# Mixture-of-experts rows scattered into the output tensor itself instead of into a scratch tensor

**Profiler page.** One profiled execution on the slowest core, in us unless ns is written; L12 is line 12 of the kernel. 1 busy time (PEld: TensorE's weight loads), 2 busy tenths in 40 slices (PEclk: granted clock), 3 DMA queues, 4 the chain that ended last, 5 costly groups with the idle time before them and its releaser, 6 DMA issues.

```text
span 2521.3 us, 52177 instructions
## 1 busy us (share of the span) xinstructions
PE 2209.7 (88%) x12141; PEld 1789.7 (71%) x12142; DVE 1289.2 (51%) x2312; ACT 1173.2 (47%) x2845; POOL 1489.7 (59%) x1493
## 2 busy tenths in 40 slices
PE   0999996689999899999999986858999999999995
PEld 0677775566666666666666664736999999999995
DVE  8799998566565666656666564452222222222221
ACT  2444442566666666666666664552223323323321
POOL 6766656577777777777777775002445444444542
PEclk9999997799999999999999999557999999999998
DMA  4000002433333333333333359266666566666564
GB/s 144 1 1 1 1 1 76 120 105 105 105 104 106 104 105 105 104 106 104 105 105 104 104 115 83 87 216 203 177 186 182 173 186 185 175 181 187 177 177 137
DMA packets 140354, 299.21 MB, mean 119 GB/s; under 512 B 31650, under 2 KB 81140, under 8 KB 140055
## 3 DMA queue, kind: packets, MB, share of 16 engines
q0 software_dynamic: 72672, 143.45, 23.2%
q1 hardware_dynamic: 67639, 155.29, 19.1%
HBM read 264.21 MB, written 40.84 MB: 121 GB/s over the span
## 4 chain that ended last, share of the span: by engine, by line
PE 62%; DVE 12%; DVEq 9%; issue 7%; POOL 5%; DMA 3%; ACT 0%; SPq 0%; POOLq 0%; ACTq 0%
PE B L1330 20%; PE B L1423 15%; PE B L1432 14%; DVE ACC L538 5%; DVEq L656 3%; POOL BIG L493 3%; DVE BIG L651 3%; DMA BIG<-table,W2A 2%; DVEq L786 2%; PE B L1303 2%; PE B L1392 1%; DVEq L778 1%; PE B L1370 1%; PE B L1235 1%; PE B L1268 1%
## 5 line engine op out<-in xcount | busy, mean ns | idle before, releaser
L493 POOL DMA_INDIRECT BIG<-table,W2A x880 | 832.1, 946 | 290.6 <-issue 231.2
L538 DVE TENSOR_TENSOR ACC<-ACC,B 128x512 f32 x880 | 605.3, 688 | 429.4 <-PE B L1330 323.0
L1330 PE MATMUL B<-BIG,W2A 128*128 128x256 f32 x1760 | 437.8, 390 | 82.5 <-DVE ACC L538 55.3
L1033 ACT ACTIVATE BIG<-B,SMALL 128x128 f32<-128x128 f32 (+1 forms) x889 | 250.4, 387 | 524.4 <-PE B L1423 524.4
L1330 PE MATMUL B<-BIG 128*128 128x256 f32 x1760 | 430.6, 389 | 48.2 <-DVE ACC L538 18.5
L1330 PEld LDWEIGHTS B<-BIG,W2A 128*128 128x128 f32 x1760 | 301.9, 189 | 195.0 <-issue 168.6
L1330 PEld LDWEIGHTS B<-BIG 128*128 128x128 f32 x1760 | 308.2, 190 | 162.4 <-issue 119.8
L1423 PEld LDWEIGHTS B<-BIG,W1A 128*128 128x128 f32 x3360 | 394.3, 193 | 7.9 <-DVE BIG L541 2.6
L1423 PE MATMUL B<-BIG,W1A 128*128 128x128 f32 x3360 | 395.0, 276 | 2.0 <-DVE BIG L541 2.0
L1432 PE MATMUL B<-W2A,BIG 128*128 x1680 | 380.2, 379 | 0.7 <-DVE BIG L538 0.7
L513 POOL DMA_INDIRECT sums<-BIG,SMALL x105 | 170.6, 1625 | 335.9 <-DMA sums<-BIG,SMALL 290.4
(11 more groups left out here) (218 smaller groups left out, 2182.0 us busy)
## 6 DMA issues: line engine op xcount, KB each, us to landing
W1A<-in_w SPq DMA_DIRECT2D x105, 1024.0 KB, 5.1
BIG<-table,W2A POOLq DMA_INDIRECT x880
W2A<-in_w SPq DMA_DIRECT2D x1, 8192.0 KB, 31.3
sums<-ACC SPq DMA_DIRECT2D x1, 6400.0 KB, 22.9
table<-ACC SPq DMA_DIRECT2D x7, 896.0 KB, 7.1
out_dram<-sums SPq DMA_DIRECT2D x1, 6250.0 KB, 22.2
W2A<-in_x SPq DMA_DIRECT2D x1, 6144.0 KB
token_x<-BIG SPq DMA_DIRECT2D x24, 256.0 KB, 2.1
```

What stands on the lines that cost most here:

```text
L493: pool.indirect_dma_start(G[h][:, u, :], None, table, bass.IndirectOffsetOnAxis(ap=dst_T[:, c:c + 1], axis=0)).then_inc(gath[h][u // 2], 16)
L538: return dve.tensor_tensor(o, a, b, op)
L1033: return nc.scalar.activation(o, i, fn, **kw)
L1330: last = mm(B[u][:, k * D:(k + 1) * D], OH[h % 2][:, u, k * P:(k + 1) * P], G[h][:, u, :], start=True, stop=True)
```

**Old kernel.**

| what | value |
|---|---|
| time, median of 3 runs | 2523.36 us (2522.85 to 2523.72) |
| time of the profiled execution | 2523.16 us |
| its span | 2521.3 us |
| TensorE busy | 2209.7 us, 88% of the span |
| VectorE busy | 1289.2 us, 51% |
| GpSimd busy | 1489.7 us, 59% |
| expert tiles in the steady state | one in 7.25 us on TensorE |
| the expert stage's first product starts at | 1727.53 us |
| the final copy is issued at | 2498.64 us |

**Task.**

```python
n_nodes, D, E, H, TOP_K = 6250, 256, 8, 1024, 2
# per node: the two experts with the largest router logits, gates = softmax over those two
# expert e of a normalised row x:  y = gelu(x @ W1[e] + b1[e]) @ W2[e] + b2[e]
out = residual
for k in range(TOP_K):
    out += gate[:, k:k+1] * expert(pick[:, k], xn)
```

**Modification.** The scratch tensor `sums` is gone. The residual is stored straight to `out` (48 whole tiles and the rest of the last one, in two DMAs), and the scattered adds go to `out`. As `out` has no rows behind the last node, unused slots need other targets: they add zero to real rows that no used slot of the same tile holds. For that VectorE finds, for each expert's last tile, which rows its used slots have reached, TensorE counts them (eight matmuls of two columns), and VectorE turns the counts into row numbers. This calculation stands in the programs of VectorE and TensorE between the inputs of tile 1 and the first step of the expert loop. The gate picks get a semaphore of their own, so that their gathers don't wait for the rows. The final copy and its wait are removed.

```diff
--- before.py
+++ after.py
@@ -141,7 +141,6 @@
         chunk_groups = dram("chunk_groups", [CPAD // UNROLL], I32)
         token_x = dram("token_x", [NT * P, D], F32)
 
-        sums = dram("sums", [(NT + 1) * P, D], F32)
         gates = dram("gates", [(PICKS + 1) * P, 1], F32)
         slot_experts = dram("slot_experts", [P], I32)
 
@@ -257,10 +256,15 @@
         pc_tokens = [grid(W1A, R0 + 8 * NE + 1472 * s, 2 * ST, PC, BF16) for s in range(2)]
         slotI, digitI = piece(BIG, 4900, PICKS, I32), piece(BIG, 5000, PICKS, I32)
         slot_at, slot_tile, pick_col = (piece(BIG, 5100 + 50 * k, PICKS, BF16) for k in range(3))
-        row_1, dump_row, dump_pick = piece(BIG, 5250, 1), piece(BIG, 5251, 1), piece(BIG, 5252, 1)
+        row_1, dump_pick = piece(BIG, 5250, 1), piece(BIG, 5252, 1)
         zero_row = BIG[0:1, 5260:5260 + ST].bitcast(BF16)
         row_f, tok_f, unused, unused_at, pick_f = (piece(BIG, 1600 + 110 * k, ST) for k in range(5))
         gates_T = BIG[0:NT, 5376:5376 + TOPK * P]
+        last_of, last_end = grid(W1A, R0, E, ST), piece(W1A, R0 + 840, E)
+        spare_f, slots_1, offset_f = (piece(W1A, R0 + 850 + 110 * k, ST) for k in range(3))
+        offset_of, before_of = piece(W1A, R0 + 1180, E), piece(W1A, R0 + 1190, E)
+        reached = grid(W1A, R0 + 1200, E, P, BF16)
+        ones_2 = piece(W1A, R0 + 1720, 2, BF16)
         slot_token, slot_row, slot_pick = piece(SMALL, 700, ST, I32), piece(SMALL, 0, ST, I32), piece(SMALL, 490, ST, I32)
         slot_eI = piece(BIG, 4690, 1, I32)
 
@@ -320,7 +324,7 @@
         xs_in, xsT_ps, xsT_ready = [sem(f"xs_in{s}") for s in range(4)], sem("xsT_ps"), sem("xsT_ready")
         hid_ps, hid_ready = sem("hid_ps"), sem("hid_ready")
         y_ps, y_free, y_ready, y_sent = sem("y_ps"), sem("y_free"), sem("y_ready"), [sem("y_sent0"), sem("y_sent1")]
-        o_sent = sem("o_sent")
+        spare_ready, spare_ps, picks_known = sem("spare_ready"), sem("spare_ps"), sem("picks_known")
         block = ctx.enter_context(nc.Block())
 
 
@@ -407,7 +411,8 @@
             sp.dma_start(gates[0:PICKS * P, :].rearrange("(c t p) o -> t c (p o)", c=TOPK, t=NT),
                          gates_T.rearrange("t (c p) -> t c p", c=TOPK)).then_inc(gates_out, 16)
             sp.wait_ge(res_ready, 1)
-            sp.dma_start(sums.rearrange("(t p) d -> p t d", p=P), acc).then_inc(sums_set, 16)
+            sp.dma_start(out[0:(NT - 1) * P, :].rearrange("(t p) d -> p t d", p=P), acc[:, 0:NT - 1, :]).then_inc(sums_set, 16)
+            sp.dma_start(out[(NT - 1) * P:N_NODES, :], acc[0:LAST, NT - 1, :]).then_inc(sums_set, 16)
             with sp.Fori(1, ST // 4) as i:
                 for s in range(4):
                     load_w1(i * 4 + s, s)
@@ -415,10 +420,6 @@
 
             sp.wait_ge(y_sent[0], 16 * (ST // 2 + 1))
             sp.wait_ge(y_sent[1], 16 * (ST // 2))
-
-            sp.dma_start(out.rearrange("(p a) d -> p (a d)", p=125), sums[0:N_NODES, :].rearrange("(p a) d -> p (a d)", p=125)
-                         ).then_inc(o_sent, 16)
-            sp.wait_ge(o_sent, 16)
 
 
         @block.gpsimd
@@ -510,18 +511,19 @@
                 pool.wait_ge(y_ready, t + 1)
                 if t >= 1:
                     pool.wait_ge(y_sent[(t - 1) % 2], 16 * ((t + 1) // 2))
-                pool.indirect_dma_start(sums, bass.IndirectOffsetOnAxis(ap=slot_row[:, t:t + 1], axis=0),
+                pool.indirect_dma_start(out, bass.IndirectOffsetOnAxis(ap=slot_row[:, t:t + 1], axis=0),
                                         y_out[t % 2], None, compute_op=ALU.add).then_inc(y_sent[t % 2], 16)
 
             pool.wait_ge(slots_ready, 1)
             for t in range(4):
                 gather_x(t)
-            pool.wait_ge(rows_known, 1)
+            pool.wait_ge(picks_known, 1)
             pool.wait_ge(gates_out, 32)
             for t in range(3):
                 gather_gate(t)
             gather_x(4)
-            pool.wait_ge(sums_set, 16)
+            pool.wait_ge(rows_known, 1)
+            pool.wait_ge(sums_set, 32)
             for t in range(ST):
                 scatter_y(t)
                 if t + 3 < ST:
@@ -929,7 +931,6 @@
                 dve.wait_ge(xs_out[s], 16 * ((NPAIR + 3 - s) // 4))
             ch.add(dve.tensor_copy(pick_col, iota[:, 0:PICKS]))
             ch.add(ts(row_1, pcol, 1.0, ALU.add))
-            ch.add(ts(dump_row, pcol, float(NT * P + 1), ALU.add))
             ch.add(ts(dump_pick, pcol, float(PICKS * P + 1), ALU.add))
             ch.add(dve.memset(zero_row, 0.0))
             ch.sync()
@@ -973,13 +974,10 @@
             ch.link(ts(row_f, tok_f, 0.0, ALU.max))
             ch.link(dve.tensor_copy(slot_token, row_f))
             dve.sem_inc(slots_ready, 1)
-            ch.add(dve.scalar_tensor_tensor(out=tok_f, in0=unused, scalar=dump_row, in1=tok_f, op0=ALU.mult, op1=ALU.add))
             ch.add(dve.scalar_tensor_tensor(out=pick_f, in0=unused, scalar=dump_pick, in1=pick_f, op0=ALU.mult, op1=ALU.add))
             ch.sync()
-            ch.add(dve.tensor_copy(slot_row, tok_f))
-            ch.add(dve.tensor_copy(slot_pick, pick_f))
-            ch.sync()
-            dve.sem_inc(rows_known, 1)
+            ch.link(dve.tensor_copy(slot_pick, pick_f))
+            dve.sem_inc(picks_known, 1)
             dve.wait_ge(gates_T_ps, 1)
             dve.tensor_copy(gates_T, B[6][0:NT, 0:TOPK * P]).then_inc(gates_T_ready, 1)
 
@@ -1016,6 +1014,36 @@
             dve.wait_ge(b2_in, 16)
             inputs(0, 0)
             inputs(1, 1)
+
+            ch.add(dve.scalar_tensor_tensor(out=offset_f, in0=unused, scalar=float(NT * P), in1=row_f, op0=ALU.mult, op1=ALU.add))
+            ch.add(ts(slots_1, iota[:, 0:ST], 1.0, ALU.add))
+            ch.add(ts(last_end, exp_tiles, 0.0, ALU.is_gt))
+            ch.add(dve.memset(ones_2, 1.0))
+            ch.sync()
+            ch.add(ts(offset_f, offset_f, pcol, ALU.subtract))
+            ch.add(tt(last_end, last_end, exp_i, ALU.mult))
+            ch.sync()
+            for e in range(E):
+                ch.add(dve.scalar_tensor_tensor(out=last_of[:, e, :], in0=slots_1, scalar=last_end[:, e:e + 1], in1=offset_f,
+                                                op0=ALU.is_equal, op1=ALU.mult))
+            ch.sync()
+            ch.link(dve.tensor_reduce(offset_of, last_of, axis=AX.X, op=ALU.add))
+            for e in range(E):
+                ch.add(ts(reached[:, e, :], iota, offset_of[:, e:e + 1], ALU.is_ge))
+            ch.sync()
+            dve.sem_inc(spare_ready, 1)
+            dve.wait_ge(spare_ps, 1)
+            ch.link(dve.tensor_copy(before_of, B[5][:, 0:2 * E:2]))
+            for e in range(E):
+                ch.add(ts(last_of[:, e, :], slots_1, last_end[:, e:e + 1], ALU.is_equal, before_of[:, e:e + 1], ALU.mult))
+            ch.sync()
+            ch.link(dve.tensor_reduce(spare_f, last_of.rearrange("p e t -> p t e"), axis=AX.X, op=ALU.add))
+            ch.link(ts(spare_f, spare_f, pcol, ALU.add))
+            ch.link(tt(spare_f, spare_f, unused, ALU.mult))
+            ch.link(tt(spare_f, spare_f, row_f, ALU.add))
+            ch.link(dve.tensor_copy(slot_row, spare_f))
+            dve.sem_inc(rows_known, 1)
+
             for t in range(4):
                 step(t, t)
             with dve.Fori(1, ST // 4 - 1) as i:
@@ -1445,6 +1473,10 @@
             inputs(0, 0)
             first_product(0, 0)
             inputs(1, 1)
+            pe.wait_ge(spare_ready, 1)
+            for e in range(E):
+                last = mm(B[5][:, 2 * e:2 * e + 2], reached[:, e, :], ones_2, start=True, stop=True)
+            last.then_inc(spare_ps, 1)
             step(0, 0)
             with pe.Fori(0, ST // 4 - 1) as i:
                 for u in range(4):
```

**Predicted.** The prediction took TensorE to pace the expert stage and the final copy to end the span. It summed 2523.4 - 22.7 (copy) + 8.0 (pause) + 1.7 (restart) = 2510.4 us, range 2507 to 2514 us, 8 times in 10.

**Outcome.** The edit hardly moved the run time (-0.36%).

The changed kernel took 2515.03 us, the median of seven runs (2512.9 to 2515.61), beside 2523.72 us for the kernel before (2521.35 to 2525.56): a ratio of 0.9964, 95% interval 0.9953 to 0.9976, or 8.7 us less. The range that was forecast ended at 2514 us. The profiled execution was the fastest of the seven, 2512.9 us with a span of 2511.0 us, against 2521.3 us before: 10.3 us less.

The account below looks back on a forecast made before the run.

Parts of the forecast that it names:

- Removing the copy frees the time from its issue to its end, 22.7 us: At the kernel's tail, dropping the final copy issued at 2498.64 us takes 22.7 us off the path, whose span ended at 2521.3.
- The calculation holds TensorE for 8.0 us: At the expert stage's start, TensorE waits before tile 1's product: 7.2 us for the first half plus 0.8 us for tiny matmuls.
- A slower restart of 1.7 us: In tile 1's product after the pause, TensorE restarts slowly: 1.7 us added, as a likely part of 2.75 us.
- The second half of the calculation is hidden: About 5 us of calculation runs beside tile 1's product and tile 0's second product (3.8 + 3.6 us), adding nothing.
- Slower by adds into the output tensor: Rival in the expert loop: scattered adds at 7.5 us per tile add some 26 us, about 2536 us; chance of slower 0.03.

**Why the prediction was wrong.**

**The main cause.** The change is 8.7 us faster (2523.72 to 2515.03 us) because the tail gave 16.7 us and the start of the expert stage took about 8 us back. Leaving out the final copy alone shortened the stretch from the last add to the end from 26.4 to 9.7 us (the kernel took 2505.3 us, 18.2 us less), and adding the row calculation alone made the kernel 8.1 us slower; -16.7 + 8.1 = -8.6 us. The timed intervals of these two runs are 6 to 9 us wide, so the sum fits no more closely than within a few us. The profiled execution of the changed kernel, the fastest of its seven, shows 16.7 us gained at the tail and 6.4 us lost ahead of it, in one trace.

**Removing the copy frees the time from its issue to its end, 22.7 us: this is the step that failed.** The time freed was 16.7 us. The prediction followed the copy's wait only, and took the issue of the copy, just after the last add had landed, for the new end. The copy did have the 22.2 us to landing that the prediction read, though counted from the start of its issue and not, as it said, from the end; the sum doesn't depend on that. But GpSimd's program closes with a DRAIN, an instruction outside the kernel's own work, that ends 7.95 us after its last instruction, and in the kernel before that was at 2504.4 us, hidden by the copy. With the copy gone it ends last: at 2510.8 us, when SyncE had been through since 2505.3 us. When GpSimd was made to wait for the landing of its last adds first, its DRAIN began later, and the span ended 12.2 us after the last add began instead of 9.7 us. The 6.0 us between 22.7 and 16.7 us are what carried the time out of the range, from the 2510.4 us forecast towards 2515.0 us. The row that shows it was in the trace of before, under the line that closes the block, but a DRAIN counts as no busy time and stands on no timeline. The profile's view of waits puts this time down as SyncE's wait for TensorE's sequencer (5.7 us). TensorE's own DRAIN had ended at 2499.9 us, though, and the semaphore events that end the program follow GpSimd's DRAIN at 2510.8 us.

The Trainium skill, "VectorE: DVE Perf Modes", The DRAIN you can't avoid, describes the DRAINs from a kernel's preamble and postamble as about 12 ns on every engine. The trace of the changed kernel agrees for SyncE (13 ns) and VectorE (19 ns). It does not for ScalarE (1394 ns) and TensorE (2717 ns), whose DRAINs end with their engine's last work at 2494.4 and 2499.9 us, nor for GpSimd (9747 ns behind an add, and 7952 ns in the kernel that waited for the landing); the measurement decides. The Trainium skill, "DMA: Bandwidth & Descriptors", SWDGE vs HWDGE vs iDMA, has accumulating DMAs issued from GpSimd only; no run here tried another engine. By that rule the last add stays GpSimd's, and so its closing DRAIN stays behind the last add.

**The calculation holds TensorE for 8.0 us: the place was right, the size too high.** It held it for 5.9 us in the changed kernel's trace. Eight products took 2.0 us where 2.4 was put, eight comparisons 1.66 us for 1.9, the preparation 0.9 us for 1.3, the eight small matmuls delayed the next product by 0.24 us for 0.8. The joins between them took about 0.2 us for 0.5, and the reduction was close, 1.03 us for 1.1.

**A slower restart of 1.7 us: right in kind, somewhat low.** After the pause tile 1's product took 5.91, 6.06 and 6.64 us in three kernels with the calculation in that place, against 3.84 us without it, so 2.1 to 2.8 us more. The granted clock fell from 1.00 (2.4 GHz) to 0.50 (1.2 GHz) while TensorE had no matmuls and rose again only within that product. When the clock rises is not the same from run to run: tile 0's product, whose code no kernel changed, took 5.2 to 6.8 us. So one trace differs from the next: from tile 0's product to tile 2's the kernels with the calculation in that place took 6.7, 7.1 and 8.8 us more than the 15.1 us before, and the timed runs gave 8.1 us for the calculation alone. Pause and restart together were forecast as 9.7 us, 1.6 us too high by the timed runs. By luck that covered a part of the 6.0 us missed at the tail.

**The second half of the calculation is hidden: right.** In the changed kernel it ran from 1740.02 to 1745.16 us beside tile 1's product, and VectorE then still waited 1.32 us for TensorE. With the first half moved ahead of tile 1's inputs, into an idle stretch of VectorE, the kernel took 2508.57 us, 6.5 us less: the calculation costs by where it stands.

**Slower by adds into the output tensor: this did not come.** In the changed kernel adds landed in 3.9 us in the median instead of 6.5 us, at one per 7.25 us. From tile 2's product to the last add it took 752.0 us, beside 752.2 us before, so TensorE's pace did not suffer by them.

**What to carry to other kernels.**

Before a last transfer is removed, look up when every engine's program is through, closing DRAINs included: the new end is the latest of them, and here it was 6 us behind the last landing. Work put between the inputs of a tile and its product was paid twice here, as a pause (5.9 us) and as a slower clock after it (2.1 to 2.8 us). The first half of the same work, put where VectorE waited for TensorE anyway, left about 1 us of cost. The stage's start, in which the clock rises, varied by a microsecond or more between traces (5.2 to 6.8 us for its first product), so take such a cost from timed runs beside a single trace.

**What the runs showed that was not expected.**

GpSimd's closing DRAIN ends 7.95 us after its last instruction in all six traces, also where its last adds had landed. SyncE's takes 13 ns, and VectorE's 19 ns in five of the traces and 125 ns in the sixth. What GpSimd's does in its 7.95 us is not shown.

The landing time of the adds has two values, and it isn't the tensor that chooses. The first two lines are of the kernel with the calculation alone (adds to the scratch tensor), the last two of the one with the first half early (adds to the output): from the issues of DMA, count and median us to landing, and from the groups of instructions, busy us, mean ns, and idle time with its releasers.

```profile
sums<-BIG,SMALL POOLq DMA_INDIRECT x105, 3.9
```

```profile
L520 POOL DMA_INDIRECT sums<-BIG,SMALL x105 | 170.6, 1625 | 342.8 <-DVE BIG L548 342.8
```

```profile
out_dram<-BIG,SMALL POOLq DMA_INDIRECT x105, 6.4
```

```profile
L514 POOL DMA_INDIRECT out_dram<-BIG,SMALL x105 | 170.7, 1626 | 336.8 <-DMA out_dram<-BIG,SMALL 288.4 <-DVE BIG L543 18.4 <-DMA out_dram<-ACC 17.4
```

Where each add was released by VectorE, it landed in 3.9 us in the median; where most were released by the landing of the add before, as in the kernel before, it took 6.4 to 6.5 us. In both cases one add went out per 7.25 us, and TensorE kept the pace. The second pattern came in the three kernels whose first add was released by the landing of the residual's store, the first pattern in the three whose first add was released by VectorE. Why the landing takes longer in the second pattern is not shown; that the adds then share the queues with the weight loads of each tile was not tested.
